# A four-part layer on one core: a low-rank product split over TensorE's column halves, norm scales split between engines, fewer waits and a new instruction order

### What does this kernel compute?

```python
def layer_norm_then(x):                      # x: (4, 512, 512) f32
    x = x + attn_a(_layernorm(x))            # low-rank token shift + a gated linear recurrence
    x = x + ffn(_layernorm(x))               # layer norm again, ternary weight, bias
    x = x + attn_b(_layernorm(x))            # 8 heads, retention with decay, group norm, mish gate
    return x + ffn(_layernorm(x))

# attn_a, the part the change touches
delta = shifted - x
lr = jnp.tanh(((x + delta * mu_x) @ Wx1).reshape(b, t, 5, 64))
mus = jnp.einsum('btnr,hnr->btnh', lr, Wx2) + x_bias
r, k, v = ((x + delta * mus[:, :, i]) @ W for i, W in ((0, Wr), (2, Wk), (3, Wv)))
w = jnp.tanh((x + delta * mus[:, :, 1]) @ Ww_a) @ Ww_b + bw
g = jnp.tanh((x + delta * mus[:, :, 4]) @ Wg_a) @ Wg_b + bg
decay = jnp.exp(-jnp.exp(w))
# per token: o = r (S + bonus k v); S = decay S + k v

# ffn
xn = layernorm(x, gamma, beta)               # of an x that is already normalised once
w_q = clip(round(w / (mean(|w|) + 1e-5)), -1, 1)
y = xn @ w_q.T + bias
```

### What does the change do?

The third low-rank product of a row (64 output columns, four chunks of the contraction) puts its even chunks in the lower 64 partitions of its bank and its odd chunks in the upper 64; ScalarE copies one half to SBUF, VectorE adds the other, and the tanh follows. The first low-rank input of row 0 (`shift`) becomes one VectorE operation in place of one on ScalarE and one on GpSimd. The norm scales take three operations (VectorE, GpSimd, VectorE) in place of four to six on GpSimd; the mean by sums moves to VectorE. For the last feed-forward row VectorE writes `f_val`, and ScalarE makes `f_hi` from it, two chunks at a time. Waits that an earlier wait of the same engine covers are dropped. The call lists of TensorE, ScalarE, VectorE and GpSimd are in a new order; only a few of their lines are shown.

```diff
@@ -411,16 +411,21 @@
                     mm = nc.tensor.transpose(dst[:, tt * P:(tt + 1) * P], xh[:, tt, c * P:(c + 1) * P], ident[:])
                 mm.then_inc(NA.xT_psum.sem, 1)
 
+
             def low_rank(m, i, chunks):
-                dst = front.open(pe, ("lr", m, i), lr_ready, i, lr_last[m]) if 0 in chunks else front.bank(("lr", m, i))
-                w = P if m < 2 else R
-                if i == 0:
+                reader, k = (lrg_ready, 1) if m == 2 else (lr_ready, lr_last[m])
+                dst = front.open(pe, ("lr", m, i), reader, i, k) if 0 in chunks else front.bank(("lr", m, i))
+                if i == 0 and m == lr_order[0]:
                     pe.wait_ge(wx1_loaded, 16)
                 for c in chunks:
-                    pe.wait_ge(xx_ready.sem, xx_ready.at(i, c + 1))
-                    mm = nc.tensor.matmul(dst[0:w, :], WA["wx1"][:, c, m * P:m * P + w], xm[2][:, c, :],
-                                          start=(c == 0), stop=(c == CC - 1))
-                    if c == CC - 1:
+                    if m == lr_order[0]:
+                        pe.wait_ge(xx_ready.sem, xx_ready.at(i, c + 1))
+                    if m < 2:
+                        mm = nc.tensor.matmul(dst[:], WA["wx1"][:, c, m * P:m * P + P], xm[2][:, c, :], start=(c == 0), stop=(c == CC - 1))
+                    else:
+                        mm = nc.tensor.matmul(dst[(LO, UP)[c % 2], :], WA["wx1"][:, c, 2 * P:2 * P + R], xm[2][:, c, :],
+                                              start=(c < 2), stop=(c >= 2))
+                    if c == CC - 1 or (m == 2 and c == CC - 2):
                         mm.then_inc(lr_psum.sem, 1)
 
 
@@ -440,10 +445,11 @@
                 key = ("proj", n, hf, i)
                 reader, k = (rk_ready, hf + 1) if n == MR else (proj_ready, ready_no[n, hf])
                 dst = front.open(pe, key, reader, i, k) if 0 in chunks else front.bank(key)
-                if i == 0:
+                if i == 0 and hf == 0:
                     pe.wait_ge(*((loaded, 16 * n_loads) if n == MR else (wkv_loaded, 32)))
                 for c in chunks:
-                    pe.wait_ge(xm_ready.sem, xm_ready.at(i, s * CC + c + 1))
+                    if hf == 0:
+                        pe.wait_ge(xm_ready.sem, xm_ready.at(i, s * CC + c + 1))
                     w = WA[{MR: "wr", MK: "wk", MV: "wv"}[n]][:, c, hf * P:(hf + 1) * P]
                     mm = nc.tensor.matmul(dst[:], w, xm[s % 3][:, c, :], start=(c == 0), stop=(c == CC - 1))
                     if c == CC - 1:
@@ -456,9 +462,9 @@
                 if i == 0:
                     pe.wait_ge(loaded, 16 * n_loads)
                 for c in chunks:
+                    pe.wait_ge(xm_ready.sem, xm_ready.at(i, 3 * CC + c + 1))
                     for j in range(2):
                         s = 2 + j
-                        pe.wait_ge(xm_ready.sem, xm_ready.at(i, s * CC + c + 1))
                         mm = nc.tensor.matmul(dst[(LO, UP)[j], :], WA["ab_a"][:, c, j * R:(j + 1) * R], xm[s % 3][:, c, :],
                                               start=(c == 0), stop=(c == CC - 1))
                         if c == CC - 1:
...
@@ -515,7 +521,8 @@
 
             def project_out(tt, i):
                 dst = front.open(pe, ("out", tt, i), NA.x_added, i, tt + 1)
-                pe.wait_ge(og_ready.sem, og_ready.at(i, HF))
+                if tt == 0:
+                    pe.wait_ge(og_ready.sem, og_ready.at(i, HF))
                 for hf in range(HF):
                     mm = nc.tensor.matmul(dst[:], sg[i % 2][:, hf, tt * P:(tt + 1) * P], WA["wo_a"][:, hf, :],
                                           start=(hf == 0), stop=(hf == HF - 1))
@@ -523,7 +530,8 @@
 
 
             def unit_transposes(norm, u, k, i):
-                dst = front.open(pe, ("fT", norm, u, k, i), F_hi[norm], i, CC * u + 2 * k + 2)
+                last = (norm, i) == (NF2, B - 1)
+                dst = front.open(pe, ("fT", norm, u, k, i), *((F_val[norm], i, CC * u + 2 * k + 2) if last else (F_hi[norm], i, CC * u + 2 * k + 2)))
                 pe.wait_ge(norm.xh_ready.sem, norm.xh_ready.at(i, 2 * u + 2))
                 for n in range(4):
                     c, tt = 2 * k + n // 2, 2 * u + n % 2
...
@@ -601,7 +609,8 @@
 
             def retain(p, jt, i):
                 dst = late.open(pe, ("ret", p, i), ret_ready, i, p + 1) if jt == 0 else late.bank(("ret", p, i))
-                pe.wait_ge(v_ready.sem, v_ready.at(i, jt + 1))
+                if p == 0:
+                    pe.wait_ge(v_ready.sem, v_ready.at(i, jt + 1))
                 for e in range(2):
                     h = 2 * p + e
                     pe.wait_ge(at_masked.sem, at_masked.at(i, sc_no(p, jt, e)))
@@ -620,130 +629,133 @@
             def project_out_b(tt, c, i):
                 key = ("b_out", tt, i)
...
-            project_out_b(3, 3, 3); unit_product(NF2, 2, 2); unit_product(NF2, 3, 2); unit_transposes(NF2, 0, 0, 3)
-            unit_transposes(NF2, 0, 1, 3); unit_transposes(NF2, 1, 0, 3); unit_transposes(NF2, 1, 1, 3); unit_product(NF2, 0, 3)
...
+            unit_transposes(NF2, 0, 0, 3); unit_transposes(NF2, 0, 1, 3); unit_transposes(NF2, 1, 0, 3)
+            unit_transposes(NF2, 1, 1, 3); unit_product(NF2, 0, 3); unit_product(NF2, 1, 3); unit_product(NF2, 2, 3)
...
+
             def shift(c, i):
-                if i == 0 and c == 0:
-                    act.wait_ge(vecs_loaded, 16)
-                if i:
-                    act.wait_ge(proj_psum.sem, proj_psum.at(i - 1, proj_no[MG, 0]))
+                act.wait_ge(proj_psum.sem, proj_psum.at(i - 1, proj_no[MG, 0]))
                 act.wait_ge(delta_ready.sem, delta_ready.at(i, c + 1))
                 activation(xm[2][:, c, :], delta[:, c, :], ACT.Identity, xs_ready, scale=V["mu"][:, c:c + 1])
 
 
-            def low_rank(m, i):
-                src = front.bank(("lr", m, i))
+            def copy_low_rank(i):
+                act.wait_ge(lr_psum.sem, lr_psum.at(i, 4))
+                activation(lr[LO, 4, :], front.bank(("lr", 2, i))[UP, :], ACT.Copy, lr_copied)
+
+            def low_rank(m, e, i):
+                if m == 2:
+                    act.wait_ge(lrg_ready.sem, lrg_ready.at(i, 1))
+                    for to in (UP, LO):
+                        activation(lr[to, 4, :], lr[LO, 4, :], ACT.Tanh, lr_ready)
+                    return
                 act.wait_ge(lr_psum.sem, lr_psum.at(i, lr_order.index(m) + 1))
-                if m == lr_order[0] and i:
+                if m == lr_order[0] and e == 0 and i:
                     act.wait_ge(mus_psum.sem, mus_psum.at(i - 1, 5 * CC))
-                for e in range(2 if m < 2 else 1):
-                    for to in (LO, UP):
-                        activation(lr[to, 2 * m + e, :], src[(LO, UP)[e], :], ACT.Tanh, lr_ready)
+                for to in (LO, UP):
+                    activation(lr[to, 2 * m + e, :], front.bank(("lr", m, i))[(LO, UP)[e], :], ACT.Tanh, lr_ready)
 
             def projected(n, hf, i):
                 act.wait_ge(proj_psum.sem, proj_psum.at(i, proj_no[n, hf]))
...
                 kw = dict(scale=V["gamma"][:, c:c + 1], bias=V["beta"][:, c:c + 1])
                 activation(f_val[:, c, :], src, ACT.Identity, F_val[norm], **kw)
                 activation(hi[:, c, 0:T // 2], src, ACT.Identity, F_hi[norm], **kw)
+
+
+            def unit_high(u, k):
+                i, cs = B - 1, slice(2 * k, 2 * k + 2)
+                if k == 0:
+                    before = unit_before(NF2, i, u)
+                    if u:
+                        act.wait_ge(g_psum.sem, g_psum.at(i, CC))
+                        act.wait_ge(v_psum.sem, v_psum.at(i, TT))
+                        act.wait_ge(qk_psum.sem, qk_psum.at(i, 2 * PAIRS))
+                    else:
+                        act.wait_ge(before[0].out_psum.sem, before[0].out_psum.at(before[1], 2 * before[2] + 2))
+                act.wait_ge(F_val[NF2].sem, F_val[NF2].at(i, CC * u + 2 * k + 2))
+                nc.scalar.activation(split_of(NF2, i, u)[0][:, cs, 0:T // 2], f_val[:, cs, :], ACT.Copy).then_inc(F_hi[NF2].sem, 2)
...
+            low_rank(0, 1, 0); row_sum(NA, 1, 1); copy_low_rank(0); projected(MK, 0, 0); row_sum(NA, 2, 1); row_sum(NA, 3, 1)
+            low_rank(2, 0, 0); row_squares(NA, 0, 1); row_squares(NA, 1, 1); projected(MK, 1, 0); row_squares(NA, 2, 1)
...
+            normalise(NF2, 0, 3); normalise(NF2, 1, 3); normalise(NF2, 2, 3); normalise(NF2, 3, 3); unit_high(0, 0)
+            unit_high(0, 1); unit_high(1, 0); unit_high(1, 1)
...
@@ -1055,11 +1083,50 @@
                     dve.wait_ge(norm.stats_step.sem, norm.stats_step.at(i - sums_before(norm, i), tt + 1))
                     nc.vector.bn_aggr(mv[:, tt, :], stats[:, tt, :]).then_inc(norm.mv_ready.sem, 1)
 
+            def row_mean(norm, i):
+                dve.wait_ge(norm.sum_ready.sem, norm.sum_ready.at(i - norm.first, TT))
+                before = norm_before(norm, i)
+                if before:
```

(142 more changed lines are left out.)

661 lines of the change are left out of this document (319 added, 342 removed).

### What did one profiled run look like?

One profiled execution on the slowest core, in us unless ns is written; L12 is line 12 of the kernel. 1 busy time (PEld: TensorE's weight loads), 2 busy tenths in 40 slices (PEclk: granted clock), 3 DMA queues, 4 the chain that ended last, 5 costly groups with the idle time before them and its releaser, 6 DMA issues. The chain is left out here.

```text
span 814.3 us, 9499 instructions
## 1 busy us (share of the span) xinstructions
PE 771.6 (95%) x3122; PEld 400.6 (49%) x3122; DVE 518.5 (64%) x779; ACT 362.5 (45%) x662; POOL 548.8 (67%) x688
## 2 busy tenths in 40 slices
PE   4799999999999999999589999999999999999995
PEld 2233333333333333443257766676666666676654
DVE  1157899998999999999536355533662545434551
ACT  4616522862185505856653535043612345134414
POOL 5366989988987988999743684245822665235844
PEclk9899999999999999999889999999999999999998
DMA  9301000000000000110140000000020000100002
GB/s 347 140 1 53 1 1 0 1 1 1 1 0 1 0 1 1 60 45 27 52 162 1 14 14 27 1 0 14 14 78 2 13 14 20 59 0 15 13 1 103
DMA packets 10927, 26.39 MB, mean 32 GB/s; under 512 B 1153, under 2 KB 2049, under 8 KB 10497
## 3 DMA queue, kind: packets, MB, share of 16 engines
q1 hardware_dynamic: 10880, 25.80, 9.0%
HBM read 21.60 MB, written 4.19 MB: 32 GB/s over the span
## 5 line engine op out<-in xcount | busy, mean ns | idle before, releaser
L1274 POOL TENSOR_TENSOR St<-St,rT 128x512 f32<-128x512 f32 x128 | 149.4, 1188 | 14.3 <-DVE St L1082 11.9
L1082 DVE TENSOR_TENSOR_SCAN St<-dT,bank 128x512 f32<-128x512 f32 x128 | 152.7, 1210 | 5.8 <-PE bank L498 3.4
L1274 POOL TENSOR_TENSOR xm<-xm,xnT 128x512 f32<-128x512 f32 x96 | 112.8, 1191 | 25.8 <-DVE xm L1017 23.7
L752 ACT ACTIVATE AT<-bank,c_shrink 128x512 f32<-128x512 f32 (+3 forms) x128 | 59.6, 532 | 107.8 <-PE bank L599 107.8
L752 ACT ACTIVATE xh<-x,sc 128x512 f32<-128x512 f32 x88 | 67.1, 786 | 74.4 <-POOL sc L1274 73.9
L1274 POOL TENSOR_TENSOR AT<-AT,c_causal 128x128 f32<-128x128 f32 x128 | 65.4, 533 | 49.5 <-ACT AT L752 48.5
L1014 DVE TENSOR_TENSOR x<-bank,x 128x512 f32<-128x512 f32 x64 | 43.8, 685 | 73.1 <-PE bank L543 43.1
L1014 DVE TENSOR_TENSOR bank<-bank,kT 128x512 f32<-128x512 f32 x128 | 84.7, 684 | 6.5 <-PE bank L485 6.3
L1017 DVE SCALAR_TENSOR_TENSOR xm<-bank,vecs,delta 128x512 f32<-128x512 f32 x80 | 57.2, 741 | 47.2 <-PE bank L435 47.1
L485 PE MATMUL bank<-vT,c_sel_row 32*128 32x512 f32 x256 | 62.0, 640 | 1.8 <-DVE St L1082 1.8
L624 PE MATMUL bank<-wo_b,retT 128*128 128x512 f32 x128 | 57.3, 597 | 0.0
(11 more groups left out here) (157 smaller groups left out, 1550.5 us busy)
## 6 DMA issues: line engine op xcount, KB each, us to landing
grow_of<-c_in_grow SPq DMA_DIRECT2D x14, 256.0 KB, 3.0
x<-x_in SPq DMA_DIRECT2D x3, 1024.0 KB, 11.6
out<-x SPq DMA_DIRECT2D x3, 1024.0 KB, 5.0
w_wx<-w_in_wx SPq DMA_DIRECT2D x1, 1280.0 KB, 7.5
x<-x_in SPq DMA_DIRECT2D x2, 512.0 KB, 3.9
x<-w_in_wq SPq DMA_DIRECT2D x1, 1024.0 KB, 13.2
mish<-w_in_q_b SPq DMA_DIRECT2D x2, 512.0 KB, 3.7
mish<-w_in_k_b SPq DMA_DIRECT2D x2, 512.0 KB, 3.6
```

The source lines that it names most:

```text
L752: nc.scalar.activation(dst, src, func, **kw).then_inc(sig.sem, 1)
L1082: nc.vector.tensor_tensor_scan(St[:, m % RING, 1:T + 1], dT[turn_of(i, m // DV)][:], vb.bank(("vb", m, i))[:], 0.0, ALU.mult, ALU.add)\
L1274: nc.gpsimd.tensor_tensor(dst, a, b, op).then_inc(sig.sem, 1)
```

### How fast was the old version?

| what | value |
|---|---|
| median of 3 runs | 817.57 us (816.41 to 820.55) |
| the profiled execution's own time | 816.18 us |
| its span in the profile | 814.3 us |
| PE busy | 771.6 us (95%) |
| VectorE (DVE) busy | 518.5 us (64%) |
| GpSimd (POOL) busy | 548.8 us (67%) |
| ScalarE (ACT) busy | 362.5 us (45%) |
| mean granted TensorE clock | 0.983 |

### What happened to the run time?

Run time went down by 1.0%.

The changed kernel takes 810.44 us, median of 4 runs (808.52 to 811.68), against 817.40 us before: the ratio is 0.9899 (95% interval 0.987 to 0.9928). The profiled execution took 811.4 us, its span is 809.6 us.

A forecast was written before the change was run, and what follows sets the result against it. The prediction took TensorE to bound attention A, with VectorE close behind. From 817.6 us it took 9 (third product), 1 (shift), 1.5 (end) and 1 (order), and added 1 for VectorE: about 806 us, range 799 to 813.

The forecast's parts named there:

- the charge for VectorE's new operations: Attention A: an add per row, about 0.7 us, and small operations per norm, some 5 us in all, fit VectorE's slack; charged 1 us.
- the gain of the third product: Attention A, TensorE: column halves cut the third low-rank product from 16.6 to 7.6 us, 9 us gone, nearly all on the path.
- its other side: Third product: copy, add and tanh on three engines stall TensorE over 2.5 us per row, VectorE becomes the limit; 819 us.
- 1 us for row 0's shift: At the start, where TensorE idles: one VectorE operation instead of two on two engines saves about 1 us.
- 1.5 us for the end: Last row: moving the values from ScalarE to VectorE saves about half of a unit's eight operations, near 1.5 us.
- 1 us for the order: At the stage changes: the new order could trim idle time by 0 to 3 us, counted as 1.
- nothing for the dropped waits: Long stretches: dropped waits count as nothing, since TensorE hardly waits there.

### Why the forecast range held, and where its sum was wrong

The forecast was 806 us with a range of 799 to 813 us, faster. The kernel takes 810.44 us, 7.0 us less than the 817.40 us before, where the terms of the forecast add up to a gain of 11.5 us. The direction was right, and that the range held is in part luck: the charge for VectorE's new operations was 5.5 us too small and the gain of the third product 3.3 us too large, and the order with the small changes brought 5.2 us more than forecast.

**The main cause of the outcome.** The time is the balance of three sums, each found by undoing parts of the change. By the ratios, which compare runs on the same chip, the whole change is worth 0.0101 of 817.4 us, 8.3 us (7.0 us by the medians). The new order with the small changes (dropped waits, row 0's shift, the last row's values, the means by sums on VectorE) gains 8.7 us: with the third product in one piece and the norm scales on GpSimd again, the kernel still has 0.9893 of the time before. The third low-rank product in column halves gains 5.7 us: undone alone, 0.9969 instead of 0.9899. The norm scales in fewer operations, two of three on VectorE, cost 6.5 us: undone alone, 0.9820 instead of 0.9899 (802.4 us against 810.4 us). Each of the three is uncertain by about 3 us by its intervals, but the product and the scales were each found twice, with the other undone and not: 5.7 and 6.0 us, 6.5 and 6.2 us.

**The third product.** Forecast: TensorE bounds attention A, the matmuls fall from 16.6 us to 7.6 us, and nearly all 9 us are on the path. Measured: they fell to 9.7 us, and the kernel gained 5.7 us. With the product alone put back they took 16.2 us, so 6.5 us were saved on TensorE; the 0.8 us between this and the gain are well inside the noise, and between the first and the last scan the stage grew by just what TensorE's busy time did, 3.8 us. That TensorE sets the pace there is borne out. What was too large is the saving. Row 0's eight matmuls took 3.68 us at the lower of the two clocks, 1.2 GHz, against 1.94 us at 2.4 GHz in the run with the sum over the weight put behind the fourth mix, where the wait ahead of them was short; that makes 1.7 of the missing 2.1 us. The rate of the other rows was as forecast (6.0 us for 24 instructions, 0.25 us each). The 16.6 us before held such a stretch as well, 5.21 us for row 0's eight, so the forecast took a rate at full clock off a sum that was in part at the lower one. The forecast also took the product as a gain by itself. Alone in the kernel before it gained nothing: 819.0 us, ratio 1.0026, with 4.6 us of new waits of TensorE for VectorE's add. This is the danger that the forecast named as its other side. In the changed kernel the profile shows no such wait; that the places of copy, add and tanh in its lists averted it is the likely reason, but no run moved them alone.

**The load on VectorE.** Forecast: two or three small operations per norm and an add per row, some 5 us, inside 11.5 us of slack in the stretch from 160 to 300 us, charged with 1 us. This step failed. The scales alone cost 6.5 us. Two things were wrong in it. The operations are not small where GpSimd is busy. Between the first and the last scan, twelve operations on 128x4 values took 8.9 us. The ten of them that began during a GpSimd operation ended 17 to 26 ns after a GpSimd operation did; the other two took 144 and 159 ns. GpSimd was busy for 276.87 of the 314.60 us of this stage, so this is the common case. And slack of an in-order engine is not free: a late operation of VectorE makes TensorE wait, although VectorE has 13 us of idle time in the stage. At 193.74 us the shift of one norm took 1.09 us, the scan behind it came late, and TensorE stood idle for 0.50 us until that scan was done; with the scales back on GpSimd this wait is absent. In all, TensorE was idle for 8.2 us between the scans in each of four profiled executions with the new scales, and for 6.5 us in both without them. So 1.7 us of the price are seen as waits. More goes with the clock: with the scales on GpSimd three of four runs had a granted clock of 0.982 and one 0.978, with the new scales 0.974 to 0.978. The full clock that TensorE lacked per execution (1 less the granted clock, times the span) was 19.8 us in the mean with the new scales and 15.2 us without; with the third product in one piece it was 20.0 and 16.2 us. If all of that is time, it is 4 to 5 us of the 6.5 us, as an upper estimate; at the one clock that both kernels had, 0.978, they took 808.52 and 806.69 us. That putting the scales on VectorE lowers the granted clock is seen in both pairs; through which of the waits it does so is not shown. Nor is it separated how much of the price is VectorE's longer operations and how much the two extra turns between engines that each norm now takes.

The delay by GpSimd is what the Trainium skill, SBUF — State Buffer, section SBUF: two separate sides, describes: VectorE and GpSimd arbitrate for a pair of ports that is "an exclusive lock, not a bandwidth split", held for a whole instruction, and a VectorE operation with two SBUF inputs (against a GpSimd operation that reads SBUF), or in a mode that uses both ports, waits it out. The trace agrees: one such operation on four columns took 1.04 us and ended 17 ns after the GpSimd operation that ran when it began. By the same rule an operation of VectorE with an input in PSUM and one in SBUF would not wait; the products of 512 columns with one input in PSUM kept their 684 ns in both kernels.

**The order, the start and the end.** Forecast: 1 us for row 0's shift, 1.5 us for the end, 1 us for the order, nothing for the dropped waits, 3.5 us together. Measured together: 8.7 us. The forecast read TensorE's full windows (140.00 of 140 us) as a stage that only a shorter list of TensorE shortens, and that held, but the order itself shortens the list of a stage. In the kernel with just these parts, TensorE has 24 instructions fewer between the first and the last scan than before: twelve transposes and four products for the mix inputs lie ahead of it now, eight feed-forward products behind. Its busy time in this stage falls by 8.0 us and the stage by 6.3 us, at the same busy time of VectorE (295.3 us). The stages ahead and behind, where TensorE has idle time (behind, it was busy for 32.0 us in the 41.5 us from 388.5 us before), become 1.5 and 2.3 us longer. That leaves 2.5 us. Another 2.3 us lie ahead of the first projection, and 3.9 us behind the last output matmul of attention B, of which 2.7 us are less time at the lower clock. These come from one profiled execution of each kernel. Which entries of the order bring the rest was not taken apart, nor what the dropped waits do.

**The start.** The step that the shift in one operation brings the low-rank products forward held: the first mix input was ready 4.3 us earlier, 23.8 us instead of 28.1 us. It brought the first mix nothing (29.25 us, before 29.21 us), because the new order puts the sum over the feed-forward weight, whose transfer lands at 27.05 us, in front of it. With the sum behind the fourth mix, the first projection starts at 33.7 us, where five profiled executions with the sum in front had 36.6 to 39.5 us, and the kernel takes 806.7 us. So the change leaves some 3 to 4 us there; the intervals of the two ratios (0.983 to 0.9885, 0.987 to 0.9928) overlap slightly.

**The end.** From the last output matmul of attention B to the end the changed kernel takes 22.4 us, before 25.0 us. With the last row's values alone back on ScalarE it took 812.3 us (ratio 0.9922, interval 0.989 to 0.9955), and this stretch took 24.1 us in one profiled execution; this fits the forecast 1.5 us, but the timed runs do not resolve it.

### What carries over to other kernels?

Moving a chain of tiny operations to another engine is priced by what that engine shares with its neighbour at that moment, not by the 0.15 us that it takes alone: look in the trace for the same form of operation beside a busy GpSimd, and leave it where its wait harms nobody. A split that saves 7 us of TensorE but adds two engine turns was worth nothing in one order of the lists and about 6 us in another, so try it together with the places of its turns. Before a shorter stage is called a gain, count its instructions: an order can move work into the next stage, and that is worth something only where the engine had idle time. And compare the granted clock of the runs, as a change of a few microseconds can be largely clock. In an order made anew, look at each engine's first entries for one that waits for a late transfer: it holds up everything behind it.

### What did the runs show of the hardware?

- The shift of row 0 on VectorE, two SBUF inputs of 128x512, took 1.30 us in the mean beside GpSimd's `difference` (one of the four took 0.74 us), where the same kind of operation with one input in PSUM takes 0.74 us:

```profile
L1045 DVE SCALAR_TENSOR_TENSOR xm<-delta,vecs,xnT 128x512 f32<-128x512 f32 x4 | 5.0, 1302 | 4.3 <-POOL delta L1361 4.3
```

- A VectorE operation on 128x4 values took 2.18 us at its longest, beside a long GpSimd operation. The view of its line gives shortest, median and longest in ns:

```profile
L1091 DVE TENSOR_SCALAR sc<-mv x6: 167/742/2180, 45.2 to 384.9; 128x4 f32<-128x4 f32 x6
```

- TensorE's clock fell behind short waits too, but not each time. In the changed kernel two gaps of 0.24 and 0.50 us, at about 193 and 196 us, came just before a stretch at the lower clock that the kernel before does not have there. Windows of the changed kernel:

```profile
190.00:200.00 10.00, 9.26 (x26) 2.69 (x26) 9.54 (x13) 2.82 (x4) 10.00 (x10) 0.84 0.00 0
200.00:210.00 10.00, 10.00 (x23) 3.68 (x20) 7.10 (x9) 1.29 (x2) 6.10 (x6) 0.82 0.00 0
```

The two windows lack 3.4 us of full clock together ((0.16 + 0.18) x 10 us). With the last row's values back on ScalarE the kernel has the same two gaps (0.23 and 0.51 us, at about 191 and 194 us), and the clock stayed at full speed behind them:

```profile
190.00:200.00 10.00, 9.26 (x30) 2.81 (x28) 10.00 (x14) 2.83 (x4) 10.00 (x10) 1.00 0.00 0
200.00:210.00 10.00, 10.00 (x35) 3.45 (x36) 9.38 (x13) 1.30 (x2) 9.27 (x9) 1.00 0.00 0
```

Three profiled executions with these gaps had a stretch at the lower clock just behind them, one had none, and the two without the gaps (the scales on GpSimd) had none. So the gaps do not bring the lower clock each time; that they make it more likely is suggested by these six.
